# Attention score matmuls over four row groups of 32, permuted query and key columns, and normalised rows moved earlier

## What was changed

- The scores of a tile become eight matmuls on 32 rows of the array, two heads and 154 columns each, four of them on four different row groups in succession. The columns of the query and key weights, and the two biases, are permuted as they are loaded, so that each group of 32 rows holds two heads of each half.
- For this, each of the two weights is loaded by four DMAs in place of one, and each of the two biases by eight in place of one: `prepare` issues 31 loads in place of 11 for layer 0, and 29 in place of 9 for layer 1.
- Layer 0: VectorE makes the normalised output rows ahead of the maxima. Layer 1: GpSimd makes them.
- GpSimd normalises the input tile ahead of the power of -1/2.
- VectorE casts the low part of the weights one step later, and ahead of the low part of the transposed rows.

```diff
--- before.py
+++ after.py
@@ -251,7 +251,7 @@
         self.bq = sb("bq", [P, DC], F32)
         self.bo_row = sb("bo_row", [P, D], F32) if LAYERS[L]["out_proj"] else None
         self.wg16 = sb("wg16", [P, 2, DC, ME], F16)
-        self.keys_bd = sb("keys_bd", [P, B, NQ, HQ, KEYS], F32)
+        self.keys_bd = sb("keys_bd", [P, B, DC, 2 * NQ, KEYS], F32)
         self.vals = sb("vals", [P, B, PC, VW, HD + 1], F32)
 
     def bias_rows(self, E):
@@ -312,12 +312,23 @@
         def sync(sp, beside=lambda: None):
             for dst, src in ((m_row, ins[f"mask{L}"]), (m_col, ins[f"mask_col{L}"])):
                 sp.dma_start(dst[:], src).then_inc(s_ml, 16)
-            loads = [(ctx_t, split(ins["ctx_t"])), (wk, split(ins[f"wk{L}"])), (wv, split(ins[f"wv{L}"])),
-                     (bk, ins[f"bk{L}"]), (bv, ins[f"bv{L}"]), 
-                     (self.wq, split(ins[f"wq{L}"])), (self.bq, ins[f"bq{L}"]),
+            by_pair = lambda ap: ap.rearrange("p (r j n) -> p j r n", r=NQ, j=DC)
+            loads = [(ctx_t, split(ins["ctx_t"])), (wv, split(ins[f"wv{L}"])), (bv, ins[f"bv{L}"]),
                      (self.wg[:, :, 0:E], split(ins[f"wg{L}"])), (self.bg_row[:, 0:E], ins[f"bg{L}"])]
             if out_proj:
                 loads += [(self.wo, split(ins["wo0"])), (self.bo_row, ins["bo0"].broadcast_to([P, D]))]
+            for dst, name in ((wk, "wk"), (self.wq, "wq")):
+                for c in range(DC):
+                    for j in range(DC):
+                        sp.dma_start(dst[:, c, j * P:(j + 1) * P].rearrange("p (r n) -> p r n", r=NQ),
+                                     by_pair(ins[f"{name}{L}"][c * P:(c + 1) * P, :])[:, j]).then_inc(s_ld, 16)
+            for r in range(NQ):
+                for j in range(DC):
+                    at_row = (r % 2) * 2 * 2 * HD + j * 2 * HD
+                    for dst, name in ((bk, "bk"), (self.bq, "bq")):
+                        sp.dma_start(dst[2 * HD * r:2 * HD * (r + 1), j:j + 1],
+                                     ins[f"{name}{L}"][at_row:at_row + 2 * HD, r // 2:r // 2 + 1],
+                                     allow_slow_non_contiguous=True).then_inc(s_ld, 16)
             for dst, src in loads:
                 sp.dma_start(dst if isinstance(dst, bass.AP) else dst[:], src).then_inc(s_ld, 16)
             if L == 0:
@@ -328,7 +339,7 @@
                 sp.dma_start(self.bg[0:n_exp], b_s[0:n_exp]).then_inc(s_bst, 16)
                 sp.wait_ge(s_bst, 16)
 
-        n_loads = 16 * (11 if out_proj else 9)
+        n_loads = 16 * (2 * DC * DC + 2 * NQ * DC + (7 if out_proj else 5))
 
         def tensor(pe, beside=lambda: None):
             pe.wait_ge(s_ld, n_loads)
@@ -411,7 +422,7 @@
                 for j in range(DC):
                     src = kt[:, j, b * KEYS:(b + 1) * KEYS].unsqueeze(1).broadcast_to([P, 8, KEYS])
                     msk = self.head_mask[:].unsqueeze(2).broadcast_to([P, 8, KEYS])
-                    dst = self.keys_bd[:, b, 2 * j:2 * j + 2].rearrange("p q h k -> p (q h) k")
+                    dst = self.keys_bd[:, b, j]
                     nc.vector.tensor_tensor(dst, src, msk, ALU.mult).then_inc(s_bd, 1)
             beside_late()
             for b in range(B):
@@ -499,10 +510,6 @@
             @block.gpsimd
             def _(pool):
                 for n in steps:
-                    if inside(n - UPD):
-                        c = n - UPD
-                        pool.wait_ge(mean_done, c + 1)
-                        nc.gpsimd.tensor_tensor(self.rstd[:, c:c + 1], self.rstd[:, c:c + 1], self.half[:, 0:1], ALU.pow).then_inc(rstd_done, 1)
                     if inside(n + 3):
                         a = n + 3
                         if a >= 2:
@@ -512,6 +519,18 @@
                         if out_proj:
                             pool.wait_ge(xn_ready, a + 1)
                             nc.gpsimd.tensor_tensor(self.x[:, a, :], self.x[:, a, :], self.bo_row[:], ALU.add).then_inc(bo_added, 1)
+                    if not out_proj and inside(n - OUT):
+                        c = n - OUT
+                        pool.wait_ge(rstd_done, c + 1)
+                        if c >= 2:
+                            pool.wait_ge(self.rows_stored[c % 2], 16 * (c // 2))
+                            pool.wait_ge(tx_turned, n + 2)
+                        nc.gpsimd.tensor_scalar(rows_n[:, c % 2, :], self.x[:, c, :], self.mean[:, c:c + 1], self.rstd[:, c:c + 1],
+                                                ALU.subtract, ALU.mult).then_inc(rows_ready, 1)
+                    if inside(n - UPD):
+                        c = n - UPD
+                        pool.wait_ge(mean_done, c + 1)
+                        nc.gpsimd.tensor_tensor(self.rstd[:, c:c + 1], self.rstd[:, c:c + 1], self.half[:, 0:1], ALU.pow).then_inc(rstd_done, 1)
                     if cfg["shared"] and inside(n - OUT):
                         c = n - OUT
                         pool.wait_ge(rows_ready, c + 1)
@@ -529,10 +548,11 @@
                         pe.wait_ge(q_t_ready, DC * a + DC)
                         if a >= 1:
                             pe.wait_ge(shifted, a)
-                        for q in range(NQ):
-                            rows = slice(HQ * HD * (q % 2), HQ * HD * (q % 2 + 1))
-                            mm = nc.tensor.matmul(ps_s[:, q, 0:HQ * KEYS], q_t[rows, a % 2, q // 2, :],
-                                                  keys_bd[rows, a // TB, q].rearrange("p h k -> p (h k)"), start=True, stop=True)
+                        for j in range(DC):
+                            for q in range(NQ):
+                                rows = slice(2 * HD * q, 2 * HD * (q + 1))
+                                mm = nc.tensor.matmul(ps_s[:, q, 2 * j * KEYS:2 * (j + 1) * KEYS], q_t[rows, a % 2, j, :],
+                                                      keys_bd[rows, a // TB, j, 2 * q:2 * q + 2].rearrange("p h k -> p (h k)"), start=True, stop=True)
                         mm.then_inc(scores_done, 1)
                     if inside(n):
                         pe.wait_ge(probs_ready, n + 1)
@@ -710,7 +730,7 @@
                     nc.vector.scalar_tensor_tensor(out=low, in0=stage[:, m, :], scalar=WSCALE, in1=high,
                                                    op0=ALU.mult, op1=ALU.subtract).then_inc(w_low, 1)
 
-                for n in steps:
+                for n in range(-3, NT + LOG):
                     if out_proj:
                         if inside(n - 2):
                             residual(n - 2)
@@ -723,6 +743,8 @@
                         if inside(n - 2):
                             spread(n - 2)
                             keep_mean(n - 2)
+                        if inside(n - OUT):
+                            rows_out(n - OUT)
                     elif inside(n - 1):
                         reciprocals(n - 1)
                         heads(n - 1)
@@ -735,11 +757,10 @@
                         keep_mean(n - 1)
                     if inside(n + 1):
                         shift(n + 1)
+                    if inside(n - 1):
+                        weight_low(n - 1)
                     if inside(n - OUT):
-                        rows_out(n - OUT)
                         columns_low(n - OUT)
-                    if inside(n):
-                        weight_low(n)
                 dve.wait_ge(logits_done, NT)
                 nc.vector.scalar_tensor_tensor(out=self.logits[:, :, 0:E], in0=ps_l, scalar=1.0 / WSCALE,
                                                in1=self.bg_row[:, 0:E].unsqueeze(1).broadcast_to([P, NT, E]), op0=ALU.mult, op1=ALU.add).then_inc(logits_out, 1)
```

## What the kernel has to compute

```python
x = x + jnp.tanh(g_xattn[0]) * _L0_xattn_ref(_layernorm(x, axis=-1), ctx_1024, ctx_1024, mask_Bx1x1xS2_bf1, ...)
x = x + jnp.tanh(g_ffn[0]) * _L0_ffn_ref(_layernorm(x, axis=-1), ...)
x = x + jnp.tanh(g_xattn[1]) * _L1_xattn_ref(_layernorm(x, axis=-1), ctx_1024, mask_BxS2_ik0, ...)
x = x + jnp.tanh(g_ffn[1]) * _L1_ffn_ref(_layernorm(x, axis=-1), ...)

# _L0_xattn_ref (layer 1: transposed weights, inverted mask, no output projection)
B, Tq, _ = q.shape
qh = _split_heads(q @ Wq + bq)
kh = _split_heads(k @ Wk + bk)
vh = _split_heads(v @ Wv + bv)
scores = jnp.einsum('bhqd,bhkd->bhqk', qh, kh) / jnp.sqrt(jnp.float32(D_K))
scores = jnp.where(mask, scores, -jnp.inf)
attn = jax.nn.softmax(scores.astype(jnp.float32), axis=-1).astype(scores.dtype)
out = jnp.einsum('bhqk,bhkd->bhqd', attn, vh)
out = out.transpose(0, 2, 1, 3).reshape(B, Tq, D_MODEL)
return out @ Wo + bo
```

## The kernel as it stood

| quantity | value |
|---|---|
| median of 3 runs | 925.74 us (922.28 to 929.65) |
| the profiled execution: its own time, its span | 922.94 us, 921.2 us |
| TensorE busy, share of the span | 767.8 us, 83% |
| VectorE busy | 579.7 us, 63% |
| ScalarE busy | 408.1 us, 44% |
| GpSimd busy | 356.1 us, 39% |
| 60 to 200 us (mostly layer 0's attention): TensorE busy, granted clock | 123.04 of 140 us, 0.98 |
| 620 to 760 us (mostly layer 1's attention): TensorE busy, granted clock | 91.93 of 140 us, 0.75 |

### Its profile

How to read it: one execution, slowest core, us unless ns; L and a number is a source line. 1 busy time by engine, 2 the same in 40 slices (tenths; PEclk the granted TensorE clock), 3 DMA queues, 4 the chain that set the end, 5 groups by cost and what they waited for, 6 DMA issues and landing times. The chain is left out here.

```text
span 921.2 us, 17197 instructions
## 1 busy us (share of the span) xinstructions
PE 767.8 (83%) x5328; PEld 589.8 (64%) x5328; DVE 579.7 (63%) x1207; ACT 408.1 (44%) x832; POOL 356.1 (39%) x403
## 2 busy tenths in 40 slices
PE   4599998699994999999996795878887429999956
PEld 3487777566662777777774684667766316777735
DVE  2677778699733666666663453666666666666633
ACT  2165665376661444444443232545444114444414
POOL 2524553445442555655562003121111044555520
PEclk9999999899997999999998777997888659999988
DMA  5112222242315554555552721112112301222218
GB/s 154 49 47 86 86 69 77 62 151 92 116 47 177 154 161 162 161 161 160 157 163 90 219 68 46 52 59 85 59 58 85 156 29 59 82 81 81 82 40 274
DMA packets 53344, 96.59 MB, mean 105 GB/s; under 512 B 9382, under 2 KB 32298, under 8 KB 53132
## 3 DMA queue, kind: packets, MB, share of 16 engines
q1 hardware_dynamic: 43564, 69.00, 24.1%
q0 software_dynamic: 9696, 26.49, 8.5%
HBM read 75.88 MB, written 19.58 MB: 104 GB/s over the span
## 5 line engine op out<-in xcount | busy, mean ns | idle before, releaser
L1042 POOL DMA_INDIRECT expert_rows_out<-l_e_y,dest_of_slot x101 | 99.7, 987 | 125.9 <-DVE l_e_y L1170 125.9
L1086 PE MATMUL l_e_ps_y<-weights,l_e_hh 128*128 x808 | 137.9, 273 | 0.4 <-DVE l_e_hl L1161 0.4
L1068 PE MATMUL l_e_ps_h<-weights,l_e_xh 128*128 x404 | 122.7, 386 | 2.2 <-DVE l_e_h_pre L1153 2.0
L1123 ACT CAST l_e_hh<-l_e_ps_t 128x512 f16<-128x512 f32 x101 | 59.2, 586 | 137.6 <-PE l_e_ps_t L1077 137.6
L1037 POOL DMA_INDIRECT l_e_xin<-rows_normalised,row_of_slot x101 | 98.2, 973 | 47.2 <-issue 35.3
L1086 PE MATMUL l_e_ps_y<-weights,l_e_hl 128*128 x404 | 110.1, 273 | 0.0
L505 POOL TENSOR_TENSOR rstd<-rstd,neg_half 128x1 f32<-128x1 f32 x32 | 18.5, 578 | 196.6 <-DVE rstd L672 196.6
L607 PE MATMUL l_ps_ta<-l_vals,weights 128*128 128x102 f32 (+1 forms) x640 | 93.8, 312 | 0.0
L1161 DVE TENSOR_TENSOR l_e_hl<-l_e_ps_t,l_e_hh 128x512 f16<-128x512 f32 x101 | 69.9, 692 | 32.7 <-ACT l_e_hh L1123 32.7
L607 PEld LDWEIGHTS l_ps_ta<-l_vals,weights 128*128 128x128 f32 (+1 forms) x640 | 89.8, 226 | 0.2
L1086 PEld LDWEIGHTS l_e_ps_y<-weights,l_e_hh 128*128 128x128 f16 x808 | 79.1, 98 | 9.0 <-issue 0.9
(11 more groups left out here) (204 smaller groups left out, 1540.3 us busy)
## 6 DMA issues: line engine op xcount, KB each, us to landing
weights<-in_weights SPq DMA_DIRECT2D x32, 512.0 KB, 4.1
l_e_b<-in_biases SPq DMA_DIRECT2D x62, 256.0 KB, 3.4
d_stage<-in_weights SPq DMA_DIRECT2D x18, 512.0 KB, 4.4
weights<-expert_rows_out SPq DMA_DIRECT2D x16, 384.0 KB, 5.4
rows_normalised<-l_rows_n SPq DMA_DIRECT2D x32, 128.0 KB, 1.7
weights<-expert_rows_out SPq DMA_DIRECT2D x16, 256.0 KB, 3.9
weights<-in_biases SPq DMA_DIRECT2D x1, 3072.0 KB, 11.0
x_all<-in_x SPq DMA_DIRECT2D x4, 512.0 KB, 7.1
```

The costliest lines, as they stand in the source:

```text
L1042: nc.gpsimd.indirect_dma_start(self.yg, bass.IndirectOffsetOnAxis(ap=self.dest_of_slot[:, c:c + 1], axis=0), y[:, c % 2, :], None).then_in ...
L1068: mm = nc.tensor.matmul(ps_h[:], part[:, t % 2, c, :], weight(t, w, c * HID, HID), start=(c == 0 and part is xh and w == 0), stop=(c == DC ...
L1086: mm = nc.tensor.matmul(ps_y[:, t % 2, 0:D], part[:, t % 2, c, :], weight(t, w, DC * HID + c * D, D), start=(c == 0 and part is hh and w = ...
L1123: nc.scalar.copy(hh[:, t % 2].rearrange("p c t -> p (c t)"), ps_t[:]).then_inc(hh_ready, 1)
```

## Measured

The edit saved 6.2% of the run time.

The changed kernel took 869.44 us (median of 4 runs, 864.69 to 874.0) beside 926.84 us for the kernel before in the same comparison; the ratio is 0.9385, with a 95% interval of 0.9318 to 0.9451.

The account below looks back on a forecast made before the run. TensorE was taken to close each step of both attentions while waiting inside it. From 925.7 us, minus 15 (layer 0), minus 32 (layer 1), plus 20 (loads), it forecast 899 us, 8 times in 10 between 880 and 917.

Parts of the forecast that it names:

- the size of layer 1's step: Layer 1's attention: a step falls from 9.8 us to 7.2 us at the upper clock; 32 us less for the whole stage.
- Layer 0's own step: Layer 0's attention: 8.34 - 0.64 - 0.3 = 7.4 us a step, 15 us less over 16 tiles.
- low stretches of the clock: Layer 1's attention: 13 steps give back 34 us, but 32 us was taken, since some slow-clock spans may stay.
- The 1.41 us that I quoted: Layer 1's attention: TensorE's wait in one step for the input tile from GpSimd, which the change removes.
- The 0.75 of the prediction: Layer 1's attention stage: TensorE's granted clock before the change, expected to stay up if the work became denser.
- The scores: Both attentions: 1.31 us over two row groups becomes 0.8 to 1.3 us over four, assumed 1.0; 0.3 us credited in layer 0's step.
- The loads: Both preparations: 20 more DMA issues each, 9.5 us at the start and 10 to 12 us in layer 0's combination; 20 us more.
- The strongest way to the other side: Whole kernel: short matmuls gain nothing, layer 1's clock stays low, loads cost more; 926 us, or 935 us with longer scores.
- Its third part: Both preparations: the small strided loads cost 15 us in each.

## Afterwards

### Why the prediction had the direction right and the size wrong

**The measured outcome.** The kernel became 57 us faster because TensorE no longer waits, once in each step of the attention, for a tile that another engine makes too late, and because in layer 1 its clock then stays up. In layer 0 that tile was the normalised rows, which VectorE made behind its subtraction; in layer 1 it was the input tile, which GpSimd could make only after VectorE's maxima, and close behind it the rows. With the order of work alone changed, the kernel took 863.02 us (ratio 0.9391 to the kernel before); with the four-row-group scores and their loads alone 941.42 us (ratio 1.0251). Layer 1's step fell from 9.8 us in the mean to 6.10 us, layer 0's from 8.34 to 6.97 us. Within the order, VectorE's later cast of the weights' low part was not tried alone, and neither were layer 0's rows.

**The step that failed: the size of layer 1's step.** I forecast 7.2 us for it, layer 0's forecast step less a little, and 32 us for the stage; it came to 6.10 us, and 50.8 us between first and last scores with 4.0 us more in the tail. The error has two parts. Layer 0's own step was forecast at 7.4 us and came to 6.97 us: the scores gave 0.5 us and not 0.3, and the order, whose wait was read as 0.64 us, took 0.86 us out of the step (8.34 to 7.48 us with the order alone). And layer 1 lacks the output projection, which I took as "a little", 0.2 us: in layer 0's trace the projection's matmuls put off what stands behind them by 0.86 us, before and after alike. 6.97 - 0.86 = 6.11 us, and 6.10 us was measured. (The projection's two transposes take another 0.27 us of TensorE's list, but in layer 1 TensorE stands for that time at the same place, until ScalarE has copied the tile that the queries are written to.) VectorE is full there too: 39.13 us of the 40 us from 600 to 640 us, beside 39.33 us of TensorE. The missing 1.1 us a step is 14 us over 13 steps. The stage with its tail was 23 us better than forecast: 14 us are these, 2 us had been held back for low stretches of the clock, and the rest lies in the first steps and the tail, which a working by 13 steps leaves out. Layer 0 was 4 us better than forecast, the other stages together 5 us.

**The wait in layer 1 was read from the wrong step.** The 1.41 us that I quoted stood in a step with a slow part, where TensorE came later to the wait. A step that began at the upper clock, at 666.08 us, had 2.08 us of waiting, and then 20 passes took 4.08 us in place of 2.46 us. So this wait was paid twice: 2.08 us standing, 1.62 us slow behind it. Nine of the 13 steps had such slow passes. With both gone a 10.50 us step comes to 6.80 us, and the order alone measured 6.60 us. The clock over layer 1's scores rose from 0.86 to 0.98. The 0.75 of the prediction was the mean of a wider window that took in the routing behind. "TensorE: Matmul & The Clock Gate" in the Trainium skill (Part 1, "What's actually happening") says that the gate follows how busy the array has been recently; by that rule waits can cost more than their length, and the trace agrees, with 4.08 us behind a wait of 2.08 us.

**One wait alone was not the cause, but two that overlap.** With GpSimd's order alone changed, the kernel took 907.57 us, 14 us less: the wait for the input tile (2.08 us) turned into one for VectorE's rows (1.52 us). With the changed kernel's layer 1 rows alone put back behind the subtraction, it took 907.4 us, 38 us more. The prediction spoke of removing both waits and priced one in each layer; in layer 1 the second stood hidden behind the first. With the wait for the rows left in these two ways, layer 1's stretch of scores took 126.1 us and 125.8 us, where it was 141.4 us before and 97.6 us with the order alone. It took both moves to clear the step. Which engine makes the rows counts little: with layer 1's rows on VectorE, but ahead of the maxima, the kernel took 870.64 us.

**The scores.** The forecast was 1.0 us a tile for 1.31 us; they took 0.81 us, so 0.50 us less a tile. This is worth something only where TensorE's list is what sets the step. With the old order it changed layer 1's stretch from 141.4 to 142.0 us, because VectorE was not ready for the maxima when the scores ended, and TensorE's wait grew by the same 0.50 us, from 1.76 to 2.26 us; with the new order, and with the loads as before, the kernel with four row groups took 848.65 us and the one without 863.02 us. The prediction credited 0.3 us a step without asking whether VectorE would be ready; with the new order the credit was due, and with 0.50 us a step. "TensorEngine Tiling (Array Packing)" (Key Properties) in the Trainium skill says that different tiles can execute weight loads and matmuls in parallel; the trace agrees: 16 weight loads on four row groups were busy for 0.57 us, 8 on two groups for 0.82 us.

**The loads.** 20 us more were forecast for the extra DMA issues, and the traces show 10.9 us at the start and 9.2 us in layer 0's combination, of which 1.4 us came back before the first scores. With the columns permuted by the host and the loads as before, the kernel took 848.65 us, 21 us less than the changed one by the medians and 15 us by the ratios to the kernel before; its layer 1 began 18.5 us earlier. This step held. The changed kernel as a whole is no faster than the order alone (ratios 0.9385 and 0.9391): its row groups just pay for the loads that they need.

**The strongest way to the other side**, which would have ended at 926 us, did not occur: the weight loads of the row groups did not take turns, and the clock rose. Its third part, small strided loads at 15 us in each preparation, was too high by 4 to 6 us.

### What to carry to other kernels

In a software pipeline over in-order engines, follow each wait of the limiting engine to the instruction that its producer stands behind, and ask which other wait ends at nearly the same time: in this kernel moving one of two such producers gave 14 us, and moving both, with the one of layer 0, some 57 us. Before crediting a shorter instruction, look whether its consumer was ready for it; the same 0.5 us a tile gave about 2 us under the old order and 14 us under the new. And price a layout change with its loads: 20 more small DMAs ahead of a single wait cost about 10 us each time, while the permutation laid out on the host needed none of them.

### What the runs showed of the hardware

- TensorE's clock fell with waits of about 2 us that came once a step: in layer 1 of the kernel before, with waits of 1.4 to 2.3 us in steps of 8.1 to 10.7 us, the granted clock was 0.86, and the same 20 passes took 2.46 us in some steps and 4.08 us in others. In layer 0, with waits of 0.64 us in steps of 8.34 us, it read 1.00. In the changed kernel, without those waits, the granted clock read 1.00 from 600 to 640 us.
- Eight fp32 matmuls on 32 rows and 154 columns over four row groups took 0.81 us (16 passes), four on 64 rows and 308 columns over two groups 1.31 us (8 passes). The next transposes, on all 128 rows, started 0.74 us and 1.23 us behind the first score pass, 0.07 and 0.08 us before the modelled end of the scores. One group of transposes starts 0.17 us before the modelled end of the last, so by these modelled ends the change of shape costs about 0.1 us at the most.
- Issuing a DMA of 32 elements (part of a bias) took the queue 0.42 us, nearly what one of a whole weight matrix took (0.46 us).
- The same 128x256 normalisation on GpSimd took 1.22 us for the input tile and 1.73 us for the rows, in one step of the changed kernel. Near the end of the stage the second one took 1.22 us as well. Which of VectorE's operations slows it was not tried.
